# Transposed shared feed-forward, unsplit experts and an own row buffer for each expert, in a three-stage decoder layer

### What is the reference?

```python
x = layernorm(x + local_attention(x))            # 16 heads of 128, masked
x = layernorm(x + latent_attention(x, ctx_512))  # 16 heads, low-rank keys and values
x = layernorm(x + mixture(x))

# mixture: E = 16 experts, 2 chosen per token, CAP = 128 rows each, D = 256, I = 176
logits = xt @ gate_w.T
scores = sqrt(softplus(logits))
_, idx = top_k(scores + gate_b, 2)
w = scores at idx, divided by their sum
pos = place of the pair in its expert's queue; valid = pos < CAP
buf[e, pos] = xt                                  # rows of the valid pairs
g = buf @ W1[e].T ; u = buf @ W3[e].T             # (128 x 256) @ (256 x 176)
out = (silu(g) * u) @ W2[e].T                     # (128 x 176) @ (176 x 256)
y = sum over the two choices of w * valid * out
shared = (silu(xt @ Ws1.T) * (xt @ Ws3.T)) @ Ws2.T
return y + shared
```

### What does the change do?

- Latent attention: the output product writes one half-bank, with three products of 256 columns; one addition of the residual in place of two. The normalising instruction is a scalar_tensor_tensor that writes into `y_all` in SBUF, from where the rows are stored to DRAM and from where the mixture takes them. The gate's weights and bias are loaded here.
- Shared feed-forward: all 32 tiles are turned and split first, in eight groups of four tiles. The up product has the weights as stationary operand and 512 tokens as columns, so its result is already turned for the down product: three products per group (128 inner columns of each of the two weights, and the two rests of 48 together). The down product takes its 32-bit operands unsplit.
- Experts: no operand is split. Six fetches are issued ahead, each into a buffer of its own. The raw weights stay in use until the down product, and their next load waits for it.
- End: all groups have a read-back buffer of their own, and the loops are unrolled.

```diff
+def gate_ahead(carried):
+    at = RAWS * WALL
+    return (carried[:, at:at + KC * EXPERTS].rearrange("p (c e) -> p c e", c=KC),
+            carried[:, at + KC * EXPERTS:at + (KC + 1) * EXPERTS])
...
-        ps_out = banks[:, 6:8, :].rearrange("p n (w d) -> p n w d", w=2)
+        ps_out = banks[:, 6:8, 0:DIM]
...
-            sp.wait_ge(stored, 16 * (UNITS - 2))
-            sp.dma_start(rows_ahead.rearrange("p (n d) -> p n d", d=DIM), out_pairs[:, 0:GROUP, :]).then_inc(next_in, 16)
+            gate_raw, bias = gate_ahead(carried)
+            gateT, gate_b = gate_next
+            sp.dma_start(gate_raw, gateT.rearrange("(c p) e -> p c e", p=P)).then_inc(next_in, 16)
+            sp.dma_start(bias, gate_b.rearrange("(a e) -> a e", a=1).to_broadcast([P, EXPERTS])).then_inc(next_in, 16)
...
-                        pe.matmul(ps_out[:, p, :, :], mix_hi[:, p, hp, :], wn[:, k, :, :], start=(k == 0), stop=False)
-                        last = pe.matmul(ps_out[:, p, 0, :], mix_lo[:, p, hp, :], wn[:, k, 0, :],
+                        pe.matmul(ps_out[:, p, :], mix_hi[:, p, hp, :], wn[:, k, 0, :], start=(k == 0), stop=False)
+                        pe.matmul(ps_out[:, p, :], mix_hi[:, p, hp, :], wn[:, k, 1, :], start=False, stop=False)
...
-                    dve.tensor_tensor(y[:, p, :], ps_out[:, p, 0, :], x_res[:, p, :], ALU.add).then_inc(left_added, 1)
-                for p in range(PAIRS):
-                    dve.wait_ge(left_added, PAIRS * unit + p + 1)
-                    dve.tensor_tensor(y[:, p, :], ps_out[:, p, 1, :], y[:, p, :], ALU.add).then_inc(right_added, 1)
+                    dve.tensor_tensor(y[:, p, :], ps_out[:, p, :], x_res[:, p, :], ALU.add).then_inc(x_added, 1)
...
-                    dve.tensor_scalar(y[:, p, :], y[:, p, :], mean_var[:, p, 0:1], rstd[:, p, 0:1],
-                                      ALU.subtract, ALU.mult).then_inc(y_done, 1)
+                    dve.scalar_tensor_tensor(y_all[:, PAIRS * unit + p, :], y[:, p, :], mean_var[:, p, 0:1],
+                                             rstd[:, p, 0:1].to_broadcast([P, DIM]), ALU.subtract, ALU.mult) \
+                        .then_inc(y_done, 1)
...
+        w_up = sb("w_up", [P, 2, KC, 3, P], F32R)
+        w_down = sb("w_down", [P, 2, DIM])
...
+        xT = sb("xT", [P, 2, KC, TOKENS], F32R)
+        act_g = sb("act_g", [P, 2, BLOCK])
+        h_odd = sb("h_odd", [P, 2, BLOCK])
+        h_sh = (rows_ahead.rearrange("p (c t) -> p c t", c=2), h_odd[:, :, :])
...
+        x_ex = routing[:, :, :, :].rearrange("p n t e -> p (n t e)").rearrange("p (n d) -> p n d", d=DIM)
+        xT_ex = sb("xT_ex", [P, 2, KC, P])
+        act_ex = sb("act_ex", [P, 2, INNER])
+        h_ex = sb("h_ex", [P, 2, 2 * P])
+        hT_ex = sb("hT_ex", [P, 2, 2, P])
+        y_slot = sb("y_slot", [P, 2, DIM])
+        back = xT[:, :, :, :].rearrange("p w c t -> p (w c t)").bitcast(F32) \
+            .rearrange("p (g k n d) -> p g k n d", g=GROUPS, k=2, d=DIM)
...
+            def load_weights(e):
+                if e == 0:
+                    sp.wait_ge(w_hi_done, 4)
+                    sp.wait_ge(w_lo_done, 3)
+                if e >= RAWS:
+                    sp.wait_ge(ex_down, e - RAWS + 1)
+                for dst, src in weight_parts(w_raw, e % RAWS, W1T[e], W3T[e], W2T[e]):
+                    sp.dma_start(dst, src).then_inc(w_landed[e % RAWS], 16)
+            for e in (1, 2, 3, 0):
+                load_weights(e)
...
             def fetch(e):
-                if e >= 4:
-                    pool.wait_ge(x_filled, TILES + e - 3)
+                if e >= AHEAD:
+                    pool.wait_ge(ex_landed[e % AHEAD], 16 * (e // AHEAD))
                 pool.indirect_dma_start(
-                    out=x_ex[:, e % 4, :], out_offset=None, in_=x[:, :],
-                    in_offset=bass.IndirectOffsetOnAxis(ap=fetch_at[:, e:e + 1], axis=0)).then_inc(ex_landed[e % 4], 16)
+                    out=x_ex[:, e, :], out_offset=None, in_=x[:, :],
+                    in_offset=bass.IndirectOffsetOnAxis(ap=fetch_at[:, e:e + 1], axis=0)) \
...
+                if e + AHEAD < E:
+                    fetch(e + AHEAD)
+            def add_choices(g):
+                pool.wait_ge(back_in[g % 4], 32 * (g // 4 + 1))
+                some = y_all[:, GROUP * g:GROUP * (g + 1), :]
+                pool.tensor_tensor(some, some, back[:, g, 0, :, :], ALU.add).then_inc(first_added, 1)
...
+            def turn_group(g):
+                if g >= 2:
+                    pe.wait_ge(xT_lo_done, g - 1)
                 for c in range(KC):
-                    last = pe.transpose(bank[:, c * P:(c + 1) * P], src[:, c * P:(c + 1) * P], ident[:, :])
+                    for t in range(GROUP):
+                        last = pe.transpose(banks[:, 2 * (g % 2) + c, t * P:(t + 1) * P],
+                                            y_all[:, GROUP * g + t, c * P:(c + 1) * P], ident[:, :])
                 last.then_inc(x_filled, 1)
...
+            def logits(g):
+                pe.wait_ge(xT_lo_done, g + 1)
+                for n in range(GROUP * g, GROUP * (g + 1)):
+                    some = slice(n * P, (n + 1) * P)
+                    for c in range(KC):
+                        pe.matmul(ps_logit[:, n, :, :], xT[:, 0, c, some], gate[:, c, :, :], start=(c == 0), stop=False)
+                        last = pe.matmul(ps_logit[:, n, 0, :], xT[:, 1, c, some], gate[:, c, 0, :],
+                                         start=False, stop=(c == KC - 1))
+                last.then_inc(logits_filled, 1)
+            def up(g):
+                some = slice(BLOCK * g, BLOCK * (g + 1))
+                for j in range(3):
+                    if g:
+                        if j == 0:
+                            pe.wait_ge(g_acted, 2 * g - 1)
+                        else:
+                            pe.wait_ge(h_done, 2 * g - 2 + j)
+                    n = 0
+                    for c in range(KC):
+                        for part, v in ((0, 0), (1, 0), (0, 1)):
+                            last = pe.matmul(banks[:, j, :], w_up[:, part, c, j, :], xT[:, v, c, some],
+                                             start=(n == 0), stop=(n == 3 * KC - 1))
+                            n += 1
+                    last.then_inc(up_filled, 1)
+            def down(g):
+                pe.wait_ge(h_done, 2 * g + 2)
+                for i in range(2):
+                    if g:
+                        pe.wait_ge(shared_added, 2 * g - 1 + i)
+                    for k in range(2):
+                        t = 2 * i + k
+                        for c in range(2):
+                            last = pe.matmul(banks[:, 3 + i, k * DIM:(k + 1) * DIM], h_sh[g % 2][:, c, t * P:(t + 1) * P],
+                                             w_down[:, c, :], start=(c == 0), stop=(c == 1))
+                    last.then_inc(y_filled, 1)
...
+            pe.wait_ge(w_lo_done, 3)
+            pe.wait_ge(w_hi_done, 4)
+            up(0)
+            up(1)
+            down(0)
+            up(2)
+            down(1)
+            pe.wait_ge(consts, CONSTS)
+            up(3)
+            pe.wait_ge(route, 1)
+            count()
+            down(2)
+            up(4)
+            down(3)
+            up(5)
+            down(4)
+            plan_chunk(0)
+            up(6)
+            plan_chunk(1)
+            down(5)
+            plan_chunk(2)
+            up(7)
+            plan_chunk(3)
+            plan_chunk(4)
+            down(6)
+            plan_chunk(5)
+            plan_chunk(6)
+            plan_chunk(7)
+            down(7)
...
+            def expert_up(m):
+                pe.wait_ge(ex_copied, m + 1)
+                pe.wait_ge(w_landed[m % RAWS], 64 * (m // RAWS + 1))
+                if m >= 2:
+                    pe.wait_ge(ex_gated, m - 1)
                 for c in range(KC):
-                    cols = slice(c * 2 * INNER, (c + 1) * 2 * INNER)
-                    for v, part in ((xT_hi, 0), (xT_hi, 1), (xT_lo, 0)):
-                        last = pe.matmul(dst, v[:, t, c, :], w[:, part, cols], start=(n == 0), stop=(n == 3 * KC - 1))
-                        n += 1
-                last.then_inc(g_filled, 1)
+                    last = pe.matmul(g_bank(m), xT_ex[:, m % 2, c, :], w_raw[:, m % RAWS, c * 2 * INNER:(c + 1) * 2 * INNER],
+                                     start=(c == 0), stop=(c == KC - 1))
+                last.then_inc(ex_up, 1)
...
+            def expert_down(m):
+                pe.wait_ge(ex_h_copied, m + 1)
+                if m >= 2:
+                    pe.wait_ge(y_copied, m - 1)
+                for c in range(2):
+                    last = pe.matmul(y_bank(m), hT_ex[:, m % 2, c, :], w_raw[:, m % RAWS, W13 + c * DIM:W13 + (c + 1) * DIM],
+                                     start=(c == 0), stop=(c == 1))
+                last.then_inc(ex_down, 1)
+            pe.wait_ge(shared_added, 2 * GROUPS)
+            turn_x(0)
+            for m in range(E):
```

(139 more changed lines are left out.)

643 lines of the change are left out of this document (196 added, 447 removed).

### What did one profiled run look like?

One profiled execution on the slowest core, in us unless ns is written; L12 is line 12 of the kernel. 1 busy time (PEld: TensorE's weight loads), 2 busy tenths in 40 slices (PEclk: granted clock), 3 DMA queues, 4 the chain that ended last, 5 costly groups with the idle time before them and its releaser, 6 DMA issues. The chain is left out here.

```text
span 1696.6 us, 37158 instructions
## 1 busy us (share of the span) xinstructions
PE 1530.4 (90%) x13956; PEld 1399.4 (82%) x13956; DVE 1002.0 (59%) x1895; ACT 834.8 (49%) x1484; POOL 391.2 (23%) x430
## 2 busy tenths in 40 slices
PE   7999999999999999999999986999999968899750
PEld 6999999999899999999999975888888868767640
DVE  4555555555555465455555551789899963554437
ACT  5564654546546455454554631555555533521533
POOL 1111111011011111101101101444444420150657
PEclk9999999999999999999999986999999998755775
DMA  6101101110110110110010017222222114300447
GB/s 215 34 1 32 31 5 26 31 31 0 31 31 0 31 31 0 31 31 24 7 31 25 0 38 183 70 69 68 72 78 75 60 57 137 114 13 2 144 135 244
DMA packets 105309, 94.85 MB, mean 56 GB/s; under 512 B 17792, under 2 KB 103216, under 8 KB 105264
## 3 DMA queue, kind: packets, MB, share of 16 engines
q1 hardware_dynamic: 103728, 90.04, 18.1%
q0 software_dynamic: 1536, 4.20, 0.8%
HBM read 71.15 MB, written 23.07 MB: 56 GB/s over the span
## 5 line engine op out<-in xcount | busy, mean ns | idle before, releaser
L373 PE MATMUL a_ps_out<-a_wvo,a_mix_hi 128*128 128x512 f32 x1024 | 370.8, 397 | 0.9
L615 DVE TENSOR_TENSOR a_mix_lo<-a_ps_mix,a_mix_hi 128x512 fp32r<-128x512 f32 x256 | 175.3, 690 | 228.2 <-ACT a_mix_hi L494 227.2
L419 PE MATMUL a_ps_qk<-a_xT_hi,a_wqk_hi 128*128 128x256 f32 x1024 | 298.3, 291 | 2.5 <-POOL a_xT_lo L289 2.4
L419 PE MATMUL a_ps_qk<-a_xT_hi,a_wqk_lo 128*128 128x256 f32 x1024 | 290.1, 283 | 0.0
L419 PE MATMUL a_ps_qk<-a_xT_lo,a_wqk_hi 128*128 128x256 f32 x1024 | 289.7, 283 | 0.0
L375 PE MATMUL a_ps_out<-a_wvo,a_mix_lo 128*128 128x256 f32 x1024 | 288.4, 282 | 0.0
L466 ACT ACTIVATE carried<-a_ps_qk 128x512 f32<-128x512 f32 x256 | 152.8, 597 | 257.8 <-PE a_ps_qk L419 255.2
L494 ACT ACTIVATE a_mix_hi<-a_ps_mix 128x512 fp32r<-128x512 f32 x256 | 152.4, 595 | 189.1 <-PE a_ps_mix L359 189.1
L373 PEld LDWEIGHTS a_ps_out<-a_wvo,a_mix_hi 128*128 128x128 f32 x1024 | 193.4, 189 | 40.8 <-DVE a_y_and_res L627 3.6
L297 POOL TENSOR_TENSOR a_x_hl<-carried,a_x_hl 64x1024 fp32r<-64x1024 f32 x32 | 77.2, 2412 | 541.2 <-ACT a_x_hl L508 541.1
L419 PEld LDWEIGHTS a_ps_qk<-a_xT_hi,a_wqk_hi 128*128 128x128 f32 x1024 | 196.3, 192 | 5.0 <-issue 2.7
(11 more groups left out here) (263 smaller groups left out, 3254.8 us busy)
## 6 DMA issues: line engine op xcount, KB each, us to landing
carried<-x SPq DMA_DIRECT2D x32, 256.0 KB, 4.1
results<-l_zeros SPq DMA_DIRECT2D x16, 512.0 KB, 3.8
a_xT_raw<-xT SPq DMA_DIRECT2D x16, 256.0 KB, 3.6
a_y_and_res<-x SPq DMA_DIRECT2D x16, 256.0 KB, 2.7
x<-a_y_and_res SPq DMA_DIRECT2D x16, 256.0 KB, 2.2
l_x_nat<-x SPq DMA_DIRECT2D x16, 256.0 KB, 3.0
l_x_res<-x SPq DMA_DIRECT2D x16, 256.0 KB, 2.7
x<-l_y SPq DMA_DIRECT2D x16, 256.0 KB, 2.2
```

The lines of the kernel that those rows point to most:

```text
L373: pe.matmul(ps_out[:, p, :, :], mix_hi[:, j % RING, hp, :], wvo[:, k, :, :], start=start, stop=False)
L419: last = pe.matmul(dst, w, v[:, c, :], start=(n == 0), stop=(n == 3 * KC - 1))
L615: dve.tensor_tensor(lo, src, hi, ALU.subtract).then_inc(mix_lo_done, 1)
```

### How long did it take before?

| | before |
|---|---|
| median of 3 runs (lowest to highest) | 1700.36 us (1698.76 to 1703.14) |
| the profiled execution's own time | 1698.33 us |
| its span in the profile | 1696.6 us |
| mean granted TensorE clock | 0.923 |
| busy: TensorE, VectorE, ScalarE, GpSimd | 1530.4, 1002.0, 834.8, 391.2 us |
| mixture: first piece on the chain of waits in it | 1399.2 us |
| mixture: up pass of the shared feed-forward | about 1404 to 1461 us |
| mixture: down pass and routing | about 1461 to 1567 us |
| mixture: experts | about 1567 to 1642 us |
| mixture: read back, add, normalise, store | about 1642 us to the end |
| the four parts of one expert's weights, each from issue to landing, median | 2.4 to 2.8 us |

### Did it help?

Faster: a run takes 4.6% less time than it did.

| | before | after |
|---|---|---|
| median of 4 executions (lowest to highest) | 1700.88 us (1698.76 to 1703.14) | 1621.08 us (1620.51 to 1622.86) |
| ratio after / before, 95% interval | | 0.9536 [0.9522, 0.9549] |
| span of the profiled execution | 1696.6 us | 1618.8 us |
| mean granted TensorE clock | 0.923 | 0.952 |

What follows compares the result with a forecast made beforehand. TensorE was taken to bound the mixture's shared feed-forward. Gains of 51 (shared feed-forward), 4 (bias), 5 (experts), 3 (tail) and 5 (attention) sum to 68 us, predicting 1632 us, range 1597 to 1668.

Steps and rivals of the forecast that it cites:

- The up products take 34 us, the down products 30 us, the stage after the splitting 86 us, if the clock is full.: Shared feed-forward: 144 up products 34 us, 64 unsplit down products 30 us; 86 us with counting, planning and waits, at full clock.
- the counting and planning: Shared feed-forward with routing: counting and planning add some 12 us to the up and down products.
- Turning and splitting first takes 26 us.: Start of the shared feed-forward: turning and splitting the rows first, in eight groups, estimated at 26 us.
- The bias no longer holds up the start: 4 us.: Start of the mixture: the bias no longer delays it, a gain of 4 us.
- the 55 forecast: Shared feed-forward with routing: 51 us less, plus 4 us from the bias no longer holding up the start.
- The experts give back 5 us, since a weight buffer is freed only by the down product.: Experts, 75 us in all: next weight load must be issued and land within one expert's step; 5 us given back.
- The tail gives 3 us.: End of the kernel: stays bound by VectorE's chain, a gain of 3 us.
- In the attention 256 columns three times cost what 512 and 256 do, and VectorE's saved addition is worth 5 us.: Latent attention: TensorE's cost for the output product unchanged; VectorE saves an addition, worth 5 us.
- The way to slower: Shared feed-forward: routing stalls leave half clock, up and down products 127 us, stage some 180, kernel 1715 us; slower 0.04.
- The sum: Whole kernel: gains of 51 + 4 + 5 + 3 + 5 = 68 us, giving 1632 us.

### Why the prediction held, and where its terms were off

**The main cause.** The change took the kernel from 1700.9 to 1621.1 us. Of the 77.8 us between the two profiled spans, 50.2 lie in the shared feed-forward with the routing, which went from 168.4 to 118.2 us. Two causes of like size are in them: TensorE has less to do and waits less, and it loses less time to the half clock. The stage's mean clock was 0.67 and is 0.79. Length times clock is what the stage would have lasted at full clock: 112.8 against 93.4 us. The saved 19.4 us of work and waits are 19 us of the gain if they are priced at full clock and 29 us at the old mean clock of 0.67; the clock's part is the rest, 31 or 21 us. This division is worked out and takes idle time at the clock's rate too.

That the clock has such a price was measured. In the kernel before it stood at 1.00 behind the two counting products in the middle of the down pass, TensorE then waited 2.8 us, and all that followed in the pass ran at 0.50. With a burst of 24 useless products in that place the clock was at 1.00 for the eight tiles behind it; they took 1.28 us each in place of 2.20, and the kernel with more work took 1695.9 us, 0.997 [0.9958, 0.9983] of its time without.

What in the new form makes the clock come up isn't shown. It isn't the unsplit down product alone, at least not reliably: put into the old form, it left three of four executions at 1703 us, with the clock at 0.50 in the one that has a trace, while the fourth took 1672.5 us at a higher mean clock (0.940 against 0.922). The changed form mixes up products of 512 columns, in rows of 18, with rows of unsplit down products, and has no turns of the inner rows between them. Behind its one long wait, at 1451 us, the clock rose from 0.50 to 1.00 in a row of down products alone. No run keeps the new form at the half clock or takes one part of it away.

**"The up products take 34 us, the down products 30 us, the stage after the splitting 86 us, if the clock is full."** Near, and the condition was the right one to name: the clock is 0.94 in this part. An up product costs 0.23 us and a down product 0.43, by the chain of the changed kernel, 33 and 28 us in all; the part behind the splitting took 76 us, from 1430.2 to 1506.2. Of the 10 us less than forecast, 3 are the products, 4 the counting and planning (7.8 us against 12) and some 2 the waits.

**"Turning and splitting first takes 26 us."** Mis-sized: 41.5 us, from the first turn to the first up product. The estimate came without a working; it is near what the pass would take at full clock, as eight groups of half the measured 5.03 us are 20 us and the start took 4 us. The pass has only narrow products left, 16 and 32 columns for the gate and 128 for the turns, and it ran at 0.50 while TensorE was busy for 38 of 39 us. In the kernel before, the same narrow products stood between six of 352 columns and the clock was 1.00. With 64 useless products of 512 columns set between them, the pass of the changed kernel came to 1.00 after 12 us and took 42.9 us, 1.4 us more for some 15 us of added work; a group's own work fell from 5.03 to 2.65 us. The Trainium skill ("TensorE: Matmul & The Clock Gate", What's actually happening) has the clock set by how busy TensorE has been recently, a busy engine getting the full clock. This trace doesn't agree where the products are narrow: busy for 38 of 39 us at 0.50. The measurement decides.

**"The bias no longer holds up the start: 4 us."** Right in kind, too large: ScalarE's first splitting instruction comes 2.7 us after the mixture's first instruction, where it came 4.8 us after it, so 2.1 us are gained. The stage as a whole, bias and all, gave 50.2 us of the 55 forecast, as the 15 us lost in splitting were mostly made up behind it.

**"The experts give back 5 us, since a weight buffer is freed only by the down product."** The mechanism was right and the size wrong: 16.1 us. The weights do set the step; without the loads of experts 4 to 15 the kernel took 1611.8 us, in its one execution, and the step from expert to expert fell from 3.2 to 2.6 us. (This takes away their traffic too, not only the wait.) What was missed is that the experts run at full clock in the changed kernel (1.00 where they had 0.76), and what the fetches do. With four fetches ahead in place of six the kernel took 1703.0 us; with four, each queued before the scatter, 1642.0 us. In both the fetched rows set the step through a round of waits, from the scatter of one expert over the next fetch to its down product, and the mean clock is lower as well. Both kept a buffer for each expert, so it is the six fetches ahead that are a condition of the experts' gain. How the 16 us divide between unsplit operands, fetches and clock wasn't measured.

**"The tail gives 3 us."** Wrong by as much: 0.7 us. VectorE's chain of addition, statistics and their sums takes 4.7 us a group in both kernels, and earlier loads change nothing in it.

**"In the attention 256 columns three times cost what 512 and 256 do, and VectorE's saved addition is worth 5 us."** Right, and low: the loop over the units gave 7.7 us and the last units 2.0, 9.7 in all. The price on TensorE is the same 0.35 us. VectorE did pace the loop: TensorE waited 9.1 us for it in 240, and 0.3 us without the second addition. With the old output product and its second addition put back, the kernel took 1632.8 us and the period of a unit went from 19.61 back to 20.15 to 20.22 us, against 20.24 in the kernel before. The new normalising form gave nothing that shows: it takes 926 ns on average in the loop, the old one 844, and with the old output product back and the new form kept the period was that of the kernel before within 0.1 us.

**The way to slower** (stalls on the routing leave the up and down products at half clock, 1715 us) didn't come about: behind the splitting TensorE waited long only once, for 2.8 us; the clock was at 0.50 for 3.3 us and back at 1.00 4.3 us after the wait. The mechanism exists: with the unsplit product and filler put into the old form, the clock fell at a wait on the routing and stayed at 0.50 for nearly all of the 100 us behind it, and the kernel took 1723.7 us, the filler's own time included.

**The sum.** The forecast gain was 68 us and the measured one 79.8. That they lie so close is in part luck: the splitting took 15 us more than forecast, and the part behind it took 10 less, the experts gave 11 more and the attention 5 more.

### What carries over to other kernels?

Price a stage of TensorE at both clocks and ask which products will stand next to each other: narrow products alone in a pass can run at half clock with TensorE fully busy, and wide ones between them, even useless ones, can cost next to nothing. Look also for the waits at which the clock falls. Before sizing a prefetch, walk the round from the buffer or queue entry that lets it go to the work that uses it, and count the steps that this round spans; one step too few turned a gain of 80 us into none. An addition on VectorE is worth removing where TensorE waits for VectorE at all, even if VectorE is busy for less of the time (89%) than TensorE (96%).

### What did the runs show of the hardware?

- The half clock can hold under a TensorE that never idles. With unsplit products and filler in the old form it stayed at 0.50 for the 60 us from 1530 to 1590 us, with TensorE busy for all 60. With split products and three filler products to a tile it was 0.50 from 1524 to 1528 us and 1.00 from there, with the same instructions on both sides.
- A wait can cost the full clock: it fell to 0.50 at the end of a wait of 2.8 us in the kernel before (1511.7 us), and 1 us after the end of one of 2.8 us in the changed kernel (1452.3 us). In the changed kernel it was back 3.3 us later, in a row of unsplit down products.
- Eight tiles of down products (256 columns, half of them on 48 rows) kept 1.00 when they found it, behind a burst of 24 products of 512 columns; the same tiles ran at 0.50 for 16 us in a row ahead of it. Behind a wait of 1.06 us, with planning products of 64 columns among them, the clock fell again. What tells apart the mixes that hold, raise or lose the clock stays open.
- Executions of one program can differ by 30 us: 1672.5 against 1703 us, at mean clocks of 0.940 and 0.922. Span times mean clock is the same within 4 us.
- An unsplit 32-bit product of 256 columns costs 0.43 us at full clock and shows as two records; the three split ones that it replaces cost 0.35 us. Unsplit doesn't save TensorE time; it saves the other engines the splitting.
